# Summing the three row parts on TensorE in the attention and the last layer of a graph network

### What is the reference?

```python
# attention (second layer)
a = ex / seg_sum[dst]                       # softmax over the edges of a node
msg = soft_label[src] * a[:, None]
rst = segment_sum(msg, dst)
...
# last layer
gate = silu(edge_attr @ W1.T + b1) @ W2.T + b2 + adapt_logit
msg = gate * h[dst] * (cw * mj)[:, None]
agg = segment_sum(msg, src) / clip(segment_sum(mj, src), 1e-8)
x = layernorm(h + agg)
```

### What was edited?

TensorE adds the three parts of all nine tiles in one bank: 27 matmuls of 48 or 49 columns instead of six of 144 or 147 and nine of 48 or 49. VectorE weighs the nine tiles in one multiply from PSUM. Take n waits for the message of n - 2, which frees its bank. In the last layer VectorE makes every second destination one-hot, before every fourth.

```diff
         def by_dve(m):
-            return SGROUPS <= m < 3 * SGROUPS or m >= 3 * SGROUPS and (m - 3 * SGROUPS) % 4 == 3
+            return SGROUPS <= m < 3 * SGROUPS or m >= 3 * SGROUPS and (m - 3 * SGROUPS) % 2 == 1
...
+                def sum_parts(m, w):
+                    for j in range(SG):
+                        for i in range(PARTS):
+                            mm = pe.matmul(bank(m % 2, w, at=j * w), ohT_n[:, m % 3, j * P:(j + 1) * P],
+                                           XP[:, cell_dst(m % SGROUPS * SG + j), i * w:(i + 1) * w],
+                                           start=(i == 0), stop=(i == PARTS - 1))
+                    mm.then_inc(s_ng, 1)
...
-                def attend_take(n, trios):
+                def attend_take(n):
...
+                    if n >= 2:
+                        pe.wait_ge(s_msg, n - 1)
+                    sum_parts(n, EW)
...
                         if n < SGROUPS:
-                            attend_take(n, (0, 1))
+                            attend_take(n)
                     if q + 1 < QUADS_IN:
                         hidden(q + 1, s_attr)
                     if q < QUADS_IN:
                         gate(q)
                     for n in steps_at(q):
-                        if n < SGROUPS:
-                            attend_take(n, (2,))
...
+                    if k == 3:
+                        if n >= 2:
+                            pe.wait_ge(s_msg, SGROUPS + n - 1)
+                        sum_parts(m, FEAT)
+                        return
...
+                    dve.wait_ge(s_ng, taken(n))
+                    dve.tensor_tensor(msg_n[:, n % 4, :, :], bank(n % 2, SG * EW).rearrange("p (j w) -> p j w", j=SG), by,
+                                      ALU.mult).then_inc(s_msg, 1)
...
                 def last_rows():
+                    build_T(3 * SGROUPS + 1)
...
+                            dve.wait_ge(s_ng, taken(m))
+                            dve.tensor_tensor(msg_n[:, e % 4, :, 0:FEAT],
+                                              bank(m % 2, SG * FEAT).rearrange("p (j w) -> p j w", j=SG),
+                                              gate_n[:, n % 4, :, :], ALU.mult).then_inc(s_msg, 1)
```

More of the change, by code:

```diff
@@ L415, in ends_by @@
             return [s for s in range(N_BUCKETS) if (s * PER_SRC + PER_SRC - 1) // SG == n]
-        SUMMED = (2,)
         def turned(m):
@@ L426, in turned, with taken @@
             k = m - 3 * SGROUPS
-            return (s_ohd, 2 * SGROUPS + k // 4 + 1) if by_dve(m) else (s_oha, SGROUPS + k - k // 4 + 1)
+            return (s_ohd, 2 * SGROUPS + k // 2 + 1) if by_dve(m) else (s_oha, SGROUPS + k - k // 2 + 1)
         def by_dve(m):
-            return SGROUPS <= m < 3 * SGROUPS or m >= 3 * SGROUPS and (m - 3 * SGROUPS) % 4 == 3
+            return SGROUPS <= m < 3 * SGROUPS or m >= 3 * SGROUPS and (m - 3 * SGROUPS) % 2 == 1
+        def taken(m, u=2):
+            if m < SGROUPS:
+                return m + 1
+            if m < 3 * SGROUPS:
+                return SGROUPS + 3 * (m - SGROUPS) + u + 1
+            return 7 * SGROUPS + m - 3 * SGROUPS + 1
         def cells_due(lag, q):
@@ L1218, in take @@
                     pe.wait_ge(*turned(m))
+                    if k == 3:
[3 more added lines that the diff above has]
+                        return
                     for u in range(SG // TRIO):
-                        pe.wait_ge(s_nev, 3 * (m - 2) + u + 1)
-                        summed = k == 3 and u in SUMMED
-                        w, steps = (FEAT, PARTS) if summed else (width, 1)
+                        if m >= SGROUPS + 2:
+                            pe.wait_ge(s_nev, 3 * (m - 2 - SGROUPS) + u + 1)
                         for j in range(TRIO):
@@ L1225, in take @@
                             at = (u * TRIO + j) * P
[L1226 to L1229, removed]
+                            mm = pe.matmul(bank(3 * (m % 2) + u, width, at=j * width), ohT_n[:, m % 3, at:at + P],
+                                           XP[:, cell_dst(T), 0:width], start=True, stop=True)
                         mm.then_inc(s_ng, 1)
@@ L1236, in give @@
                     if k in (1, 2):
-                        pe.wait_ge(s_nev, 3 * (m + 1))
+                        pe.wait_ge(s_nev, 3 * (m - SGROUPS + 1))
                         slot = m % 4
@@ L1358, in turn @@
                     if m >= 3:
-                        act.wait_ge(s_ng, 3 * (m - 2))
+                        act.wait_ge(s_ng, taken(m - 3))
                         if m < SGROUPS:
@@ L1394, in _ @@
                     for u in range(SG // TRIO):
-                        act.wait_ge(s_ng, 3 * m + u + 1)
+                        act.wait_ge(s_ng, taken(m, u))
                         act.wait_ge(s_nr, m - 3)
@@ L2205, in far_rest @@
                 mark = red[:, 1, 0:1, 0]
-                for done, n in ((s_go, 1), (s_rowc, N_BUCKETS), (s_ohd, 2 * SGROUPS + SGROUPS // 4), (s_oha, 2 * SGROUPS), (s_msg, 2 * SGROUPS)):
+                for done, n in ((s_go, 1), (s_rowc, N_BUCKETS), (s_ohd, 2 * SGROUPS + SGROUPS // 2), (s_oha, 2 * SGROUPS), (s_msg, 2 * SGROUPS)):
                     for i in range(n):
@@ L2268, in build_T @@
                     if m >= 3:
-                        dve.wait_ge(s_ng, 3 * (m - 2))
+                        dve.wait_ge(s_ng, taken(m - 3))
                     dve.tensor_scalar(ohT_n[:, m % 3, :], rb[:, m % 3, :], place_c[:, 0:1], None, ALU.is_equal) \
@@ L2365, in last_rows @@
                             dve.wait_ge(s_rest, e - 3)
[L2366 to L2373, removed]
-                            dve.wait_ge(s_gld[n % 4], 16 * (n // 4 + 1))
[L2375 to L2384, removed]
+                            dve.wait_ge(s_gld[n % 4], 16 * (n // 4 + 1))
+                            dve.wait_ge(s_ng, taken(m))
+                            dve.tensor_tensor(msg_n[:, e % 4, :, 0:FEAT],
+                                              bank(m % 2, SG * FEAT).rearrange("p (j w) -> p j w", j=SG),
+                                              gate_n[:, n % 4, :, :], ALU.mult).then_inc(s_msg, 1)
                         if 2 <= n < SGROUPS + 2:
```

### What does the profiler show before the change?

One profiled execution on the slowest core, in us unless ns is written; L12 is line 12 of the kernel. 1 busy time (PEld: TensorE's weight loads), 2 busy tenths in 40 slices (PEclk: granted clock), 3 DMA queues, 4 the chain that ended last, 5 costly groups with the idle time before them and its releaser, 6 DMA issues.

```text
span 6605.2 us, 108451 instructions
## 1 busy us (share of the span) xinstructions
PE 4623.2 (70%) x37344; PEld 3649.9 (55%) x37345; DVE 5021.7 (76%) x10137; ACT 2950.8 (45%) x5365; POOL 3966.0 (60%) x3829
## 2 busy tenths in 40 slices
PE   6667767777777754676676766776399899566664
PEld 4466666555555542444444444444388788456553
DVE  3377777676667673677777777777988888999999
ACT  1000000000000002666666666666498899688885
POOL 3277777777777776777777777777000000466664
PEclk6555555555555555555555555555599999666665
DMA  3766422222222222444444444444266566566664
GB/s 91 143 204 202 133 58 55 62 54 55 56 54 55 55 44 44 74 80 77 79 76 80 77 77 78 79 80 77 46 196 195 180 204 198 136 159 159 159 159 99
DMA packets 1443327, 691.91 MB, mean 105 GB/s; under 512 B 1147827, under 2 KB 1249023, under 8 KB 1442641
## 3 DMA queue, kind: packets, MB, share of 16 engines
q1 hardware_dynamic: 1337873, 573.82, 37.2%
q0 software_dynamic: 104896, 110.96, 7.8%
HBM read 555.78 MB, written 128.65 MB: 104 GB/s over the span
## 4 chain that ended last, share of the span: by engine, by line
POOL 37%; DVE 16%; issue 16%; DMA 13%; PE 10%; ACT 7%; SPq 1%; DVEq 0%; ACTq 0%; POOLq 0%
POOL by_src L767 20%; POOL ring L756 17%; DMA rb<-dst_rows 9%; PE ps L1043 3%; DVE meta_b L2278 3%; ACT rb L1356 3%; DMA ring<-h_table,meta_b 2%; DVE meta_b L2270 2%; PE ps L1227 2%; DMA by_src<-meta_a,row_src 2%; DVE ring L2370 1%; PE ps L891 1%; PE ps L877 1%; ACT meta_b L1363 1%; DVE WX L1905 1%
## 5 line engine op out<-in xcount | busy, mean ns | idle before, releaser
L756 POOL DMA_INDIRECT ring<-h_table,meta_b x1616 | 1699.8, 1052 | 645.9 <-issue 475.1
L767 POOL DMA_INDIRECT by_src<-meta_a,row_src x1612 | 1654.2, 1026 | 519.7 <-issue 481.7
L1043 PE MATMUL ps<-ring,WX 128*128 128x48 f32 x4384 | 1022.5, 415 | 385.3 <-DMA ring<-h_table,meta_b 372.2
L1043 PEld LDWEIGHTS ps<-ring,WX 128*128 128x128 f32 x4384 | 975.3, 331 | 425.0 <-DMA ring<-h_table,meta_b 404.5
L843 POOL TENSOR_TENSOR VQ<-ring,meta_b 128x432 f32<-128x432 f32 x273 | 270.0, 989 | 1353.4 <-ACT meta_b L1411 1353.4
L1227 PE MATMUL ps<-WX,meta_b 128*128 128x147 bf16 (+2 forms) x9009 | 744.1, 239 | 457.5 <-ACT meta_b L1363 294.1
L2278 DVE TENSOR_TENSOR meta_b<-big,meta_a 128x1152 bf16<-128x1152 bf16 x1092 | 1001.8, 918 | 0.3 <-PE ps L1249 0.3
L1227 PEld LDWEIGHTS ps<-WX,meta_b 128*128 128x128 bf16 x9009 | 629.9, 111 | 534.2 <-ACT meta_b L1363 341.7
L1284 ACT ACTIVATE until_sorted<-until_sorted,halfpi 128x1612 f32<-128x1612 f32 x1 | 1.6, 1638 | 1989.9 <-DVE until_sorted L1622 1989.9
L1084 PE MATMUL ps<-meta_a,w1T 40*48 40x256 f32 x806 | 432.5, 638 | 537.4 <-ACT meta_a L1292 509.4
L1397 ACT ACTIVATE meta_b<-ps 128x441 bf16<-128x441 f32 x1638 | 739.4, 568 | 105.5 <-PE ps L1227 101.3
(11 more groups left out here) (273 smaller groups left out, 8013.1 us busy)
## 6 DMA issues: line engine op xcount, KB each, us to landing
rb<-dst_rows SPq DMA_DIRECT2D x819, 288.0 KB
rb<-src_rows SPq DMA_DIRECT2D x273, 288.0 KB
by_src<-default SPq DMA_DIRECT2D x44, 1456.0 KB
meta_a<-by_src SPq DMA_DIRECT2D x273, 216.0 KB, 3.0
rb<-lo_rows SPq DMA_DIRECT2D x202, 256.0 KB, 3.3
meta_a<-in_attrT SPq DMA_DIRECT2D x402, 80.0 KB
ring<-h_table,meta_b POOLq DMA_INDIRECT x1616
by_src<-meta_a,row_src POOLq DMA_INDIRECT x1612
```

The costliest lines, as they stand in the source:

```text
L756: pool.indirect_dma_start(ring[:, gg % RING, j, 0:width], None, table, bass.IndirectOffsetOnAxis(ap=index(g * GROUP + j), axis=0)) \
L767: pool.indirect_dma_start(by_src, bass.IndirectOffsetOnAxis(ap=row_src[:, t:t + 1], axis=0), rec[:, q % RECS, j, :], None).then_inc(s_sc[q ...
L1043: mm = pe.matmul(acc_of(FROM[T] + h, FEAT), W[:, i, j, h * P:(h + 1) * P], ring[:, g % RING, t, 0:FEAT], start=False, stop=False, skip_gro ...
```

### How fast was the old version?

| | |
|---|---|
| median of 3 runs | 6597.14 us (6593.91 to 6628.6) |
| profiled execution, its span | 6607.18 us, 6605.2 us |
| busy: PE, DVE, ACT, POOL | 70%, 76%, 45%, 60% |
| granted TensorE clock, mean | 0.579 |
| chain that ended last | POOL 37%, DVE 16%, issue 16%, DMA 13%, PE 10%, ACT 7% |
| L767 POOL indirect DMA x1612 | 1654.2 us busy, 1026 ns each, 519.7 us idle before |
| L1227 PE matmul ("take") x9009 | 744.1 us busy, 239 ns each |

### What was predicted before the run?

VectorE bounded the last layer, with TensorE next at 2.75 us a step; 6597 less 147 us there and 20 us in the attention's tail gave 6430 us, 6340 to 6530 eight times in ten.

### What happened to the run time?

Run time went down by 3.4%.

The changed kernel takes 6382.38 us (median of 4 runs, 6377.27 to 6391.41) against 6598.25 us for the kernel before in the same comparison: a ratio of 0.9656, 95% interval 0.9623 to 0.9690, or 216 us less. The forecast was 6430 us.

A forecast was written before the change was run, and what follows sets the result against it.

The forecast's parts named there:

- its sum: Whole kernel: 6597 us less 147 in the last layer and 20 in the attention's tail, 6430 us.
- the next bound: Last layer: TensorE comes next after VectorE, 36 matmuls at 75 ns, 2.7 us a step, 2.75 with waits.
- the feared way to a slower kernel: Last layer: clock stays at 0.5 to 0.6, matmuls take 99 ns, 3.6 us a step; 6660 us; slower 0.06.
- The forecast that the clock would rise: Last layer: a busier TensorE should get the plain layers' higher clock, 1.00 instead of 0.60, 75 ns a matmul.
- forecast at 2.0: Last layer: GpSimd stays near 2.0 us a step.
- its next bound, 2.1 us a step: Last layer, engines other than TensorE: VectorE falls to 1.7 to 2.1 us a step, ScalarE to 2.1.
- the tail: Attention after GpSimd's last rows: some 20 steps, about 1 us saved a step, 20 us.

### Why was the prediction right, and where its sum was off?

**The main cause.** In the last layer VectorE was busy all the time, 3.27 us a step, and the change took two reductions and a second weighing from it: four operations of 2.31 us a step became one multiply of 0.595 us. VectorE fell to 77 us of 100 and the layer from 889.0 to 694.3 us, 195 of the 216 us gained. The prediction named this cause and its size per step (2.31 to about 0.6 us) rightly.

**The two parts of the layer need each other.** With the sums on TensorE but the old share of one-hots the layer took 772.0 us, with ScalarE busy 96 of 100 us; with the one-hots alone it took 858.8 us. The parts alone give 117.0 and 30.2 us, together 194.7: once VectorE is relieved, ScalarE would be next, and the one-hots relieve that. The prediction had both in its sum (VectorE 1.7 to 2.1 us a step, measured 2.0; ScalarE 2.1, measured 2.15).

**The step that was mis-sized: the next bound.** The prediction held that TensorE comes next, with 36 matmuls at 75 ns, 2.7 us, and rounded to a step of 2.75. TensorE needs far less: the 27 narrow matmuls of a step take 0.86 us at a granted clock of 1.00 and the 9 wide ones 0.77, 1.63 us in all, and TensorE is busy 68.5 us of 100, 1.73 us a step. The 75 ns came from the plain layers' matmuls of 147 columns and were put on ones of 48 as well. Even at a granted clock of 0.50 the 27 narrow ones take 1.26 us, no more than the 15 matmuls of the take before. So the feared way to a slower kernel, a low clock with 99 ns for each matmul and 3.6 us a step, was not there: at 1.26 us for the 27 and 1.26 for the 9 the lower clock would need at most 2.5 us, an estimate that adds the two. The forecast that the clock would rise did come true, from 0.60 to 0.84 in the last layer. Its reason, a busier TensorE, is not shown: the busy time rose only from 66.2 to 68.5 us in 100, with twice as many matmuls in it.

**What sets the step instead: GpSimd, forecast at 2.0 and measured at 2.55 us.** The prediction took GpSimd's two subtractions a step at the length that they had before. After the change GpSimd is 99% busy with them. With half the columns in them and all else kept, the layer fell from 694.3 to 642.5 us; with the gate transfers left out instead, it stayed at 694.0 us although the DMA share went from 0.86 to 0.40. So it is GpSimd and not the transfers, although the transfers ran at 202 GB/s as in the plain layers and VectorE waited for them. That GpSimd needs 2.55 and not 2.0 us is contention with VectorE: without VectorE's source one-hots its operations fell from 1.24 and 1.38 us to 0.99 each, and the layer to 644.2 us, 2.37 us a step. What would set the step next, ScalarE (92% busy there) or the transfers (a DMA share of 0.89), the runs do not separate. The Trainium skill, "SBUF — State Buffer", section "Who interferes with whom", says that a VectorE instruction with two SBUF inputs contends with a GpSimd instruction that reads SBUF, and that one with at most one SBUF input, outside the 2-port modes, does not; the traces agree: the source one-hot, with two SBUF inputs, takes 0.81 us between GpSimd's operations and 1.60 beside one in the kernel before, while the multiply whose first input is in PSUM takes 0.59 to 0.61 us on average in every run that has it, also where GpSimd is 99% busy.

**The two errors partly cancelled, and that was luck.** TensorE was put too high by about 1 us a step and GpSimd too low by 0.55. The step was forecast to go from 3.29 to 2.75 us and went from 3.27 to 2.55, a layer gain of 195 instead of 147 us. With TensorE at its measured 1.7 us the prediction's own sum would have gone by its next bound, 2.1 us a step: by that estimate the layer would have gained 1.19 x 273 = 325 us and the kernel would have come to about 6250 us, further from the measured 6382 than the forecast was, and on its other side.

**The attention.** The forecast was no gain while GpSimd sends the records and 20 us in the tail behind them. With the attention's part alone the kernel took 34 us less than before (a ratio of 0.9946, 0.9929 to 0.9963). VectorE's time fell by 233 us in 1600 while GpSimd was sending, and the sending did not get shorter: 2147.5 us from the first record to the last, 2144.4 before. From the last record to the end of the attention it took 72.7 us there and 70.4 to 71.2 us in the five runs of the changed kernel and its variants, against 95.0 and 93.0 in the two traces with the old attention: 20 to 25 us, as forecast. What the rest of the 34 us is, if it is more than scatter between executions, the runs don't show.

### What carries over to other kernels?

When the busiest engine of a stage is relieved, look at the next ones not by their present lengths but by what will run beside what: here GpSimd's two operations went from 0.99 and 1.09 us to 1.24 and 1.38 with VectorE's one-hots beside them, and GpSimd became the bound at 99% busy. A move that is worth little or nothing alone (ScalarE's one-hots to VectorE, 30 us) can be worth 78 us after another one, so parts of a change are to be priced in the order in which they take effect. Price a matmul by ones of its own width, not by the mean of another stage: here 75 ns were put on matmuls that took 32.

### What did the runs show of the hardware?

- Narrow matmuls are much cheaper than the wide ones beside them: 27 of 48 columns, each with its own weight load, take 0.86 us at a granted clock of 1.00 (32 ns each) and 1.26 us at 0.50 (47 ns each); 9 of 144 columns take 0.77 and 1.26 us (86 and 140 ns). These are records whose ends are modelled; from the start of such a run to the start of the next it is less: 0.70 us for the 27 (26 ns each) and 0.61 for the 9 (68 ns each) at 1.00, and 1.09 us for the 27 at 0.50. The Trainium skill, "TensorE: Matmul & The Clock Gate", section "Back-to-back issue gap", gives about 81 ns for pairs of load and matmul of 128 columns; no run here has that width, and the pairs of 144 columns, which are wider, were 68 ns apart in runs of nine.
- GpSimd's subtraction of 432 columns takes 0.98 us at its shortest, 0.99 without VectorE's two-input operations beside it and up to 1.64 with them; one of 216 columns takes 0.58 us at its shortest and 0.83 to 0.85 on average beside them. Half the work did not halve the time.
- A wholly busy VectorE can still get faster without losing work: the kernel with the one-hots alone gave it more to do, left it busy 600 us of 600, and the step fell from 3.27 to 3.16 us, since the overlap with GpSimd moved to another operation.
